# The softmax shift by four 32x32 tiles of TensorE in place of one 128x128 multiplication

## The chip, the cores and the metric

The kernel runs on one core of a Trainium2 chip. The metric is the device time of one execution in microseconds (us). The kernel before took 1034.91 us, the median of 3 runs (1034.66 to 1037.26). TensorE is called PE here, its weight loads PEld, VectorE DVE, ScalarE ACT, GpSimd POOL.

## The reference

The model is one layer of four parts over 32 sequences of 256 tokens with 128 features. Each part is a residual on a layer norm:

```
x = x + attn_a(layernorm(x))      # 16 heads of 8, window of 32 keys, q and k RMS-normed, biases
x = x + ffn(layernorm(x))         # FP4 quantised in blocks of 16, 128 -> 352 -> 128, silu gate
x = x + attn_b(layernorm(x))      # one causal head of 128
x = x + ffn(layernorm(x))         # the same FFN again
```

The change is inside the softmax of attn_a:

```
allowed = (i[None, :] <= i[:, None]) & (i[:, None] - i[None, :] < 32)
scores  = where(allowed, einsum('bhqd,bhkd->bhqk', q, k) * scale, -inf)
attn    = softmax(scores, axis=-1)          # exp(scores - row maximum) / sum
out     = einsum('bhqk,bhkd->bhqd', attn, v)
```

## The kernel before

Everything is float32, and one sequence has two tiles (i = 0, 1) of 128 tokens. The program is a software pipeline: in turn t (37 turns in all), attention a's projections work on sequence t, its scores, softmax and values on t-1 (`LAG_A2`), the first FFN (c = 0) on t-2, attention b on t-3 and the second FFN (c = 1) on t-4. Each engine has a function `turn` in which the steps of all of these stand in an order written by hand; PE's is at L1250. Semaphores named in `done[...]` join the engines. Nothing reorders steps at run time: a step that waits holds back all that is behind it on its engine.

For the windowed attention, each block of 32 queries (j = 0 to 3 within a tile) needs only a window of 64 keys. The scores of a tile of 128 queries lie in two PSUM banks, `ps_s[0]` and `ps_s[1]`. A bank holds 128 partitions (4 query blocks of 32) by 512 columns (8 heads by 64 keys), so that row p has eight row maxima, one per head.

- `scores(i, part)` (L1067) writes the additive mask and then q times k, in 32x32 tiles of the PE array: the rows of the array are those of a head group g, its columns those of query block j. Each of its calls makes 8 mask matmuls and 8 q-k matmuls of 256 columns; a float32 matmul runs as two passes, so the trace counts 16 of the latter. The matmuls with the same g go to the same PSUM bank, into its four strips of 32 partitions.
- `smax` (L765) on DVE reduces a bank to the negated row maxima `mx`, and two small DVE steps split them into two bfloat16 parts, `mx1` and `mx2`.
- `shift(i, b)` (L1092) on PE adds the negated maxima to the bank by two matmuls with the bfloat16 identity `identb` as the stationary operand. Each head's maximum is broadcast over its 64 columns. There are four shifts in a turn: (0,0), (0,1), (1,0), (1,1).
- `exp` (L493) on ACT reads the shifted bank and writes `probs`; `probs_transpose` (L1100) and `values` (L1110) on PE follow. `values` works in column tiles of 128x32 of the array.

PE's neighbours of the four shifts, in the order of the program: `x_transpose(0)`, **shift(0,0)**, `gate(0,0)`; then `up(0,1)`, **shift(0,1)**, `values(0,0)`; then `gate(1,1)`, **shift(1,0)**, `b_scores`, **shift(1,1)**, `probs_transpose(1,0)`. The two numbers of `gate`, `up` and `h_transpose` are FFN and tile. `x_transpose` (L1149) puts the transposed, quantised FFN input into `ps_u`, ACT's `x_t` (L509) copies it to `f_xt`, and `gate` (L1135) needs that copy; a later gate also needs DVE's `f_g` (L877), which frees the bank `ps_g`. `b_scores` (L1215) starts and ends with a bfloat16 mask matmul of 128 columns. At the end of a turn the values go through DVE (`o_rs`, `o_n`), a transpose and a projection on PE, and the residual `y_in`, on which the next turn's FFN depends.

Of the kernel before, what the change touches and what calls it, by code (L numbers as in the profile page):

```python
# [22 lines left out]
P = 128  # L23
QD = 32
# [68 lines left out]
def build(nc, x_dram, wq, bq, wk, bk, wv, bv, wo, bo, qn_w, kn_w, W_Q, W_K, W_V, w_gate, w_up, w_down, out_dram):  # L93
# [9 lines left out]
    NJ = P // QD  # L103
    WIN = 2 * QD
# [12 lines left out]
    with ExitStack() as ctx:  # L117
        def sb(name, shape, dt=F32):
            return ctx.enter_context(nc.sbuf_tensor(name, shape, dt))

        def bank(name, dt=F32):
            return ctx.enter_context(nc.psum_tensor(name, [P, 512 if dt == F32 else 1024], dt))
# [35 lines left out]
        identb = sb("identb", [P, P], BF16)  # L158
# [32 lines left out]
        mx2 = sb("mx2", [P, TILES, G * NJ], BF16)  # L191
# [55 lines left out]
        ps_s = [bank("ps_s0"), bank("ps_s1")]  # L247
# [779 lines left out]
        def _(pe):  # L1027
            def mm(out, lhsT, rhs, start=True, stop=True):
                return pe.matmul(out, lhsT, rhs, start=start, stop=stop, skip_group_check=True)  # L1029
# [13 lines left out]
            for w in range(2):  # L1043
                for c in range(FC):
                    n = P if c < FC - 1 else FT
                    z = pe.transpose(ps_s[w][:, c * P:c * P + n], ffn_q[0:n, (w * FC + c) * P:(w * FC + c) * P + D],
                                     ident[0:n, 0:n])
                z.then_inc(setup_pe, 1)
            for c in range(FC):
                n = P if c < FC - 1 else FT  # L1050
                z = pe.transpose(ps_pt[0:n, c * P:c * P + D], ffn_q[:, 2 * FC * P + c * P:2 * FC * P + c * P + n], ident[:])
# [40 lines left out]
            def shift(T, i, b):  # L1092

                T.wait(done["mx2"], LAG_A2, 2 * TILES, 2 * i + b + 1)
                for m in (mx1, mx2):
                    z = mm(ps_s[b][:], identb[:], m[:, i, 8 * b:8 * b + 8].unsqueeze(2).to_broadcast([P, 8, WIN]),
                           False, m is mx2)
                z.then_inc(done["s_shift"], 1)

            def probs_transpose(T, i, r):  # L1100
# [149 lines left out]
            def turn(T):  # L1250
# [17 lines left out]
                if T.on(LAG_A2): shift(T, 0, 0)  # L1268
# [6 lines left out]
                if T.on(LAG_A2): shift(T, 0, 1)  # L1275
# [12 lines left out]
                if T.on(LAG_A2): shift(T, 1, 0)  # L1288
# [35 lines left out]
```

## Time and profile before

| | |
|---|---|
| time, median of 3 runs | 1034.91 us |
| time of the profiled execution | 1034.93 us |
| its span in the trace | 1033.2 us |
| PE busy, weight loads busy | 865.3 us (84%), 598.1 us (58%) |
| DVE busy | 828.5 us (80%) |
| ACT busy | 655.3 us (63%) |
| POOL busy | 502.0 us (49%) |
| chain that ended last, by engine | PE 62%, ACT 14%, DVE 10%, issue 10% |
| the shift's matmuls on PE | 256 of 128x512, 77.0 us busy, 383 ns each |

How to read it: an instruction's busy time counts from its start to its modelled end. Matmuls overlap, so the busy times of a group add up to more than the time that PE spends on it. What a group takes of PE's time is better read from start to start: from the start of its first matmul to the start of what follows. The chain is followed back from the last instruction; a row on it sets the end.

### The profile page before, as it was taken

Reading aid. Unit: us, or ns where it says so; the run is one execution under the profiler, and the core shown is the slowest. Engines: PE = TensorE matmul, PEld = TensorE weight load, DVE = VectorE, ACT = ScalarE, POOL = GpSimd, SP = SyncE. Lnnn points to the kernel's source line nnn. Section 1 sums busy time; section 2 is a strip of 40 time slices with the busy share of each in tenths; the row PEclk is TensorE's granted clock in tenths of the full one; section 3 lists DMA queues with packets and bytes.
Section 4 is the critical chain, followed back from the end, with each engine's and each line's share of the span. In section 5 each row is a group of like instructions: output and inputs, shape, how many; then the busy total and the mean of one; then the engine's idle time right before and its main releaser. Section 6 shows DMA issues by size and latency. Waiting matters only on the chain.

```text
span 1033.2 us, 33492 instructions
## 1 busy us (share of the span) xinstructions
PE 865.3 (84%) x12145; PEld 598.1 (58%) x12145; DVE 828.5 (80%) x2886; ACT 655.3 (63%) x1506; POOL 502.0 (49%) x902
## 2 busy tenths in 40 slices
PE   0577889999888888899989889989998888898654
PEld 0345556666666666666666666666666666665443
DVE  7346788898888888889888888888988888888642
ACT  0244676677767766667767766766777676765431
POOL 4112445455555554455555555545555555544431
PEclk9978999999999999999999999999999999999876
DMA  1000001100111101100011110111001110100000
GB/s 54 16 16 3 22 28 33 33 24 16 33 33 32 33 28 33 32 31 18 24 33 32 33 32 28 33 33 34 17 23 33 32 33 28 33 28 27 21 16 16
DMA packets 42916, 28.60 MB, mean 28 GB/s; under 512 B 3648, under 2 KB 42752, under 8 KB 42752
## 3 DMA queue, kind: packets, MB, share of 16 engines
q1 hardware_dynamic: 41808, 25.91, 8.2%
q8 instruction: 98, 1.61, 0.7%
q14 instruction: 66, 0.54, 0.2%
q10 hardware_dynamic: 944, 0.54, 0.2%
HBM read 9.66 MB, written 4.19 MB: 13 GB/s over the span
## 4 chain that ended last, share of the span: by engine, by line
PE 62%; ACT 14%; DVE 10%; issue 10%; POOL 2%; DMA 1%; SPq 1%; DVEq 0%; POOLq 0%; ACTq 0%
PE ps_s L1029 9%; PE ps_m L1029 9%; PE ps_g L1029 9%; PE ps_x L1029 7%; PE ps_u L1029 7%; PE ps_a L1029 7%; PE ps_pt L1107 6%; PE ps_x L1161 3%; ACT v_win L471 3%; ACT f_ht L471 3%; ACT k_st L548 2%; ACT f_hlift L501 2%; ACT a_xn L524 2%; PE ps_u L1154 1%; DVE f_bn L649 1%
## 5 line engine op out<-in xcount | busy, mean ns | idle before, releaser
L429 POOL TENSOR_TENSOR f_hq<-f_hr,h_short 128x352 f32<-128x352 f32 x128 | 100.7, 787 | 154.7 <-DVE f_hr L674 154.7
L421 POOL TENSOR_TENSOR f_hs<-f_h,h_inv 128x704 f32<-128x704 f32 x64 | 88.8, 1388 | 175.9 <-DVE h_inv L851 175.9
L1029 PE MATMUL ps_x<-wd_t,f_ht 128*128 128x128 f32 x768 | 120.4, 295 | 16.8 <-ACT f_ht L471 16.8
L1029 PEld LDWEIGHTS ps_x<-wd_t,f_ht 128*128 128x128 f32 x768 | 101.6, 197 | 45.9 <-ACT f_ht L471 26.0
L471 ACT ACTIVATE probs_t<-ps_pt 128x512 f32<-128x512 f32 x128 | 76.1, 595 | 63.1 <-PE ps_pt L1107 63.1
L1029 PE MATMUL ps_g<-wgu_t,f_xt 128*128 128x352 f32 x256 | 104.8, 491 | 2.3 <-ACT f_xt L471 0.5
L1029 PE MATMUL ps_u<-wgu_t,f_xt 128*128 128x352 f32 x256 | 98.9, 468 | 0.0
L496 ACT ACTIVATE probs<-ps_s 128x512 f32<-128x512 f32 x128 | 76.5, 598 | 27.3 <-PE ps_s L1029 25.7
L768 DVE TENSOR_REDUCE mx<-ps_s 128x8 f32<-128x512 f32 x128 | 84.5, 681 | 6.5 <-PE ps_s L1029 6.5
L1161 PE MATMUL ps_x<-ident,f_hq 128*128 128x128 f32 x384 | 69.1, 291 | 24.2 <-POOL f_hq L429 14.1
L471 ACT ACTIVATE f_ht<-ps_x 128x384 f32<-128x384 f32 x128 | 63.9, 499 | 34.2 <-PE ps_x L1161 31.4
L1107 PE MATMUL ps_pt<-ident,probs 128*128 128x128 f32 x512 | 79.9, 279 | 3.7 <-ACT probs_t L471 2.6
L1029 PE MATMUL ps_s<-mx,identb 128*128 128x512 bf16 x256 | 77.0, 383 | 4.1 <-DVE mx L779 4.0
L524 ACT ACTIVATE f_xn<-y_in,f_nb,f_rstd 128x128 f32<-128x128 f32 x128 | 56.2, 486 | 38.2 <-issue 27.9
L877 DVE SCALAR_TENSOR_TENSOR f_g<-f_tanh,ps_g 128x352 f32<-128x352 f32 x128 | 65.4, 511 | 17.7 <-ACT f_tanh L491 15.8
L1107 PEld LDWEIGHTS ps_pt<-ident,probs 128*128 128x128 f32 x512 | 58.0, 142 | 37.1 <-ACT probs L496 17.0
L1029 PE MATMUL ps_s<-k_st,q_t 32*32 32x256 f32 x2048 | 79.4, 378 | 0.0
L1161 PEld LDWEIGHTS ps_x<-ident,f_hq 128*128 128x128 f32 x384 | 45.5, 146 | 57.9 <-issue 39.8
L885 DVE TENSOR_TENSOR f_h<-f_g,ps_u 128x352 f32<-128x352 f32 x128 | 66.5, 519 | 8.0 <-PE ps_u L1029 1.8
L491 ACT ACTIVATE f_tanh<-ps_g 128x352 f32<-128x352 f32 x128 | 59.6, 466 | 20.2 <-PE ps_g L1029 17.3
L671 DVE SCALAR_TENSOR_TENSOR f_hu<-f_hlift,f_hs 128x704 f32<-128x704 bf16 x64 | 57.1, 891 | 10.4 <-ACT f_hlift L501 10.0
L1029 PEld LDWEIGHTS ps_g<-wgu_t,f_xt 128*128 128x128 f32 x256 | 41.7, 194 | 33.5 <-ACT f_xt L471 18.3
(184 smaller groups left out, 2232.8 us busy)
## 6 DMA issues: line engine op xcount, KB each, us to landing
f_res<-y_in SPq DMA_DIRECT2D x64, 128.0 KB, 2.0
x_ln<-in_L_attn_a_x_dram SPq DMA_DIRECT2D x32, 128.0 KB, 2.3
x_res<-in_L_attn_a_x_dram SPq DMA_DIRECT2D x32, 128.0 KB, 2.8
b_res<-y_out SPq DMA_DIRECT2D x32, 128.0 KB, 2.2
out_dram<-y_out SPq DMA_DIRECT2D x32, 128.0 KB, 1.8
ffn_raw<-in_L_ffn_w_down_dram ACTq DMA_DIRECT2D x1, 176.0 KB, 6.3
ffn_raw<-in_L_ffn_w_gate_dram ACTq DMA_DIRECT2D x2, 64.0 KB, 4.7
ffn_raw<-in_L_ffn_w_up_dram ACTq DMA_DIRECT2D x2, 64.0 KB, 5.5
```

The lines of the kernel that those rows point to most:

```text
L421: pool.tensor_tensor(f_hs[:, c].rearrange("p (b k) -> p b k", k=FP4_BLOCK), f_h[:, c].rearrange("p i (b k) -> p (i b) k", k=FP4_BLOCK), h_ ...
L429: pool.tensor_tensor(f_hq[:, c, i, 0:FF].rearrange("p (b k) -> p b k", k=FP4_BLOCK), f_hr[:, c, i * FF:i * FF + FF].rearrange("p (b k) -> ...
L471: return act.activation(out, in_, ACT.Copy)
L491: act.activation(f_tanh[:, c, i], ps_g[:, 0:FF], ACT.Tanh).then_inc(done[f"f_tanh_{c}"], 1)
L496: act.activation(probs[:, i, b], ps_s[b][:], ACT.Exp).then_inc(done["p"], 1)
L524: z = act.activation(out[:, i], x[:, i], ACT.Identity, bias=nb[:, i:i + 1], scale=rstd[:, i:i + 1])
L768: dve.tensor_reduce(mx[:, i, b * 8:b * 8 + 8], ps_s[b][:].rearrange("p (a c) -> p a c", c=WIN), AX, ALU.max, negate=True).then_inc(done["m ...
L877: dve.scalar_tensor_tensor(f_g[:, c, i], f_tanh[:, c, i], 1.0, ps_g[:, 0:FF], ALU.add, ALU.mult).then_inc(done[f"f_g_{c}"], 1)
L885: dve.tensor_tensor(f_h[:, c, i], f_g[:, c, i], ps_u[:, 0:FF], ALU.mult).then_inc(done[f"f_h_{c}"], 1)
L1029: return pe.matmul(out, lhsT, rhs, start=start, stop=stop, skip_group_check=True)
L1107: z = pe.transpose(ps_pt[:, a * P:a * P + P], probs[:, i, r, a * P:a * P + P], ident[:])
L1161: z = pe.transpose(ps_x[:, k * P:k * P + P], f_hq[:, c, i, k * P:k * P + P], ident[:])
```

## The change

The shift adds the same values to the same PSUM bank, but each 128x128 matmul becomes four, one for each 32x32 tile on the diagonal of the array (rows 32j to 32j+31 of the array, columns 32j to 32j+31). The identity has nothing off its diagonal blocks. Each of the four streams 512 columns on 32 partitions and writes its own strip of 32 partitions of the same bank. The order is mx1 for j = 0 to 3, then mx2 for j = 0 to 3; the semaphore is raised by the last.

```diff
                 T.wait(done["mx2"], LAG_A2, 2 * TILES, 2 * i + b + 1)
                 for m in (mx1, mx2):
-                    z = mm(ps_s[b][:], identb[:], m[:, i, 8 * b:8 * b + 8].unsqueeze(2).to_broadcast([P, 8, WIN]),
-                           False, m is mx2)
+                    for j in range(NJ):
+                        rows = slice(QD * j, QD * j + QD)
+                        z = mm(ps_s[b][rows, :], identb[rows, rows],
+                               m[rows, i, 8 * b:8 * b + 8].unsqueeze(2).to_broadcast([QD, 8, WIN]), False, m is mx2)
                 z.then_inc(done["s_shift"], 1)
```

A shift then has 8 matmuls and 8 weight loads where it had 2 and 2. Nothing else changes its place. On PE, in the second half of a turn from `up(1,0)` to the second `probs_transpose` after it, the program before reads (each row: line, operation, output and inputs, partitions x columns written, count):

```order
L1029 MATMUL ps_u<-wgu_t,f_xt 128x352
L1029 MATMUL ps_g<-wgu_t,f_xt 128x352
L1029 MATMUL ps_s<-mx,identb 128x512 x2
L1029 MATMUL ps_m<-tri_mask,identb 128x128
L1029 MATMUL ps_m<-b_xt,b_tv 128x128
L1029 MATMUL ps_m<-b_xt,b_tv 128x256
L1029 MATMUL ps_m<-tri_mask,identb 128x128
L1029 MATMUL ps_s<-mx,identb 128x512 x2
L1107 MATMUL ps_pt<-ident,probs 128x128 x4
L1029 MATMUL ps_u<-wgu_t,f_xt 128x352
```

The same stretch of PE's program after the change (the lines below the edit are two higher):

```order
L1029 MATMUL ps_u<-wgu_t,f_xt 128x352
L1029 MATMUL ps_g<-wgu_t,f_xt 128x352
L1029 MATMUL ps_s<-mx,identb 32x512 x8
L1029 MATMUL ps_m<-tri_mask,identb 128x128
L1029 MATMUL ps_m<-b_xt,b_tv 128x128
L1029 MATMUL ps_m<-b_xt,b_tv 128x256
L1029 MATMUL ps_m<-tri_mask,identb 128x128
L1029 MATMUL ps_s<-mx,identb 32x512 x8
L1109 MATMUL ps_pt<-ident,probs 128x128 x4
L1029 MATMUL ps_u<-wgu_t,f_xt 128x352
```

Both shifts of this stretch stay where they were, between matmuls that use the whole array.

## Rows read from the trace of the kernel before

**Rows 1.** Busy time by stretch, one turn: PE, PEld, DVE, ACT, POOL, PEclk, DMA, GB/s.

```profile
499.65:528.55 28.90, 25.96 (x381) 18.14 (x379) 25.03 (x89) 20.30 (x48) 15.38 (x29) 1.00 0.10 29
```

**Rows 2.** Chain that ended last, in order of time: start us, us, what.

```profile
500.19 0.94 PE ps_x L1029 x6
...
518.24 0.63 PE ps_a L1029 x32
518.89 0.37 DVE o_rs L924
...
529.09 0.94 PE ps_x L1029 x6
```

**Rows 3.** Waits of PE from 100 to 900 us: total us, times, longest us.

```profile
PE ps_m L1029 <- DVE y_in L918: 29.6, 28, 1.6
PE ps_a L1238 <- DVE o_n L941: 28.8, 28, 1.2
...
PE ps_s L1029 <- DVE mx L779: 1.0, 1, 1.0
```

**Rows 4.** Timeline of PE, start us, us, engine line op out<-in: first half of the turn.

```profile
502.04 0.38 PE L1154 MATMUL ps_u<-ident,f_xq 128*128 128x128 f32 x2
502.26 0.59 PE L1029 MATMUL ps_s<-mx,identb 128*128 128x512 bf16 x2
502.90 0.86 PE L1029 MATMUL ps_g<-wgu_t,f_xt 128*128 128x352 f32 x2
503.59 0.61 PE L1107 MATMUL ps_pt<-ident,probs 128*128 128x128 f32 x4
...
504.63 0.49 PE L1161 MATMUL ps_x<-ident,f_hq 128*128 128x128 f32 x3
505.13 0.83 PE L1029 MATMUL ps_g<-wgu_t,f_xt 128*128 128x352 f32 x2
...
506.40 0.59 PE L1029 MATMUL ps_s<-mx,identb 128*128 128x512 bf16 x2
506.93 0.45 PE L1029 MATMUL ps_a<-v_win,probs_t 128*32 128x18 f32 x32
```

**Rows 5.** Timeline of PE, the middle of the turn, around the scores.

```profile
508.30 0.38 PE L1154 MATMUL ps_u<-ident,f_xq 128*128 128x128 f32 x2
508.61 0.30 PE L1029 MATMUL ps_s<-win_mask,identb 32*32 32x256 bf16 x8
508.73 0.61 PE L1029 MATMUL ps_s<-k_st,q_t 32*32 32x256 f32 x16
509.27 0.55 PE L1161 MATMUL ps_x<-ident,f_hq 128*128 128x128 f32 x3
...
511.01 0.66 PE L1107 MATMUL ps_pt<-ident,probs 128*128 128x128 f32 x4
511.50 0.60 PE L1029 MATMUL ps_m<-b_xt,wqk_b 128*128 128x256 f32 x2
511.94 0.61 PE L1029 MATMUL ps_m<-w_v_b,b_xt 128*128 128x128 f32 x4
```

**Rows 6.** Timeline of PE, around the third shift and behind the fourth.

```profile
513.57 0.59 PE L1029 MATMUL ps_s<-mx,identb 128*128 128x512 bf16 x2
514.00 0.22 PE L1029 MATMUL ps_m<-tri_mask,identb 128*128 128x128 bf16 x1
...
515.25 0.60 PE L1107 MATMUL ps_pt<-ident,probs 128*128 128x128 f32 x4
515.69 0.76 PE L1029 MATMUL ps_u<-wgu_t,f_xt 128*128 128x352 f32 x2
```

**Rows 7.** Timeline of all engines behind the first shift: what PE waits for there.

```profile
502.89 0.30 PEld L1029 LDWEIGHTS ps_g<-wgu_t,f_xt 128*128 128x128 f32 x2 [0.54 <-ACT f_xt L471]
...
503.54 0.42 PEld L1107 LDWEIGHTS ps_pt<-ident,probs 128*128 128x128 f32 x4 [0.35 <-ACT probs L496]
...
504.49 0.49 DVE L877 SCALAR_TENSOR_TENSOR f_g<-f_tanh,ps_g 128x352 f32<-128x352 f32 x1
```

## The prediction

> **What bounds the kernel now.** I read the chain of waits first, then PE's waits, then the timeline of one turn. In the chain the reader sees that from 500.19 us to 518.87 us every piece is a PE piece, that then DVE's `o_rs` takes over from the last `values`, and that the same `ps_x` step comes round 28.90 us later [rows 2]. So about 18.7 us of a 28.9 us turn are PE's, one matmul behind the other. The rest of the turn (518.9 to 529.1) passes through DVE and ACT, but it starts at the end of those PE pieces. In PE's list of waits the large ones all lie in that second part: 28.8 us on `o_n` and 29.6 us on `y_in` in 28 turns. The shift's own wait for `mx` is 1.0 us, once [rows 3]. DVE is nearly as busy as PE, 25.03 of 28.90 us, and PE's clock is at its full 2.4 GHz (granted 1.00) through the turn [rows 1]. All four shifts lie in the PE part, so what they take from start to start, beyond any slack next to them, is paid once in every turn.
>
> **The streaming: no change.** Before, a shift takes 0.43 us from start to start (513.57 to 514.00): two matmuls of 512 columns at 0.215 us [rows 6]. After, it has 8 matmuls in 4 tiles. How tiles behave is seen in the scores. Eight mask matmuls of 256 columns in eight different tiles take 0.12 us together (508.61 to 508.73), where one behind the other they would need 8 x 0.107 = 0.86 us, so they run side by side [rows 5]. The q-k matmuls, two passes in each of eight tiles, take 0.54 us (508.73 to 509.27). The two passes of a whole-array matmul of the same 256 columns take 0.44 us (511.50 to 511.94) [rows 5]. The second pass's weights are thus loaded under the first. So I take the streaming as 0.43 us again, with mx2's weights loaded under mx1. Issue is no bound: 32 matmuls with their loads go out in 0.38 us for `values` (busy 0.45, [rows 4]), 12 ns each, and a shift gets 6 more of each.
>
> **Going into tiles: 0.09 us.** The same two transposes take 0.22 us in front of a whole-array matmul (502.04 to 502.26, [rows 4]) and 0.31 us in front of the first mask matmul in a tile (508.30 to 508.61, [rows 5]).
>
> **Coming out of tiles: 0.10 us.** That is the 0.54 us of the q-k tiles against 0.44 us, above. A little of it is the staggered start of the tiles, which a shift has too.
>
> **The first whole-array weights after tiles: 0.05 us.** Four transposes take 0.49 us right behind tiles (511.01 to 511.50, [rows 5]) and 0.44 us in a run of whole-array work (515.25 to 515.69, [rows 6]). Their first weights were not loaded ahead.
>
> The Trainium skill (TensorEngine Tiling (Array Packing), Key Properties) says that a change of the tiling mode drains the array, whereas going to another tile of the same mode does not. The rows agree, with 0.09 and 0.10 us at a change. By a rule without a drain, the sum below would be zero.
>
> **The four places.**
> - shift(0,1), between `up` and `values`. Before, there is a change of form behind it already: 506.40 to 506.93 is 0.53, not 0.43 us [rows 4]. After, one going in is added, and the one going out is between tiles of 32 columns; I take it as the same 0.10. **+0.09.**
> - shift(1,0), between `gate` and `b_scores`: in 0.09, out 0.10, and behind it a short bfloat16 mask matmul (514.00, [rows 6]) whose own late load is not shown. I bound it by 0 and the 0.05 of the transposes and take 0.03. **+0.22.**
> - shift(1,1), between `b_scores` and `probs_transpose`: 0.09 + 0.10 + 0.05. **+0.24.**
> - shift(0,0), between `x_transpose` and `gate`: 0.19 more. But here PE stands still anyway: 502.26 to 502.90 is 0.64 us for 0.43 us of work, because the gate's weights wait for ACT's `f_xt` [rows 4, 7]. `f_xt` hangs on the transpose in front of the shift, not on the shift. 0.21 us of slack covers 0.19. What remains is exp(0,0), which starts 0.1 us later, and `probs_transpose` with it, whose weights wait for `probs` at 503.54 [rows 7]. That delay is met by a second slack: three transposes at 504.63 need 0.33 us, but the gate behind them starts 0.50 us later (505.13) because it waits for DVE's `f_g`, 504.49 to 504.98 [rows 4, 7]. 0.17 us covers 0.1. **0**, and if either cover is gone, up to 0.1 (the sum below would be 3 us higher).
>
> **Sum.** 0 + 0.09 + 0.22 + 0.24 = 0.55 us a turn. Attention a's softmax runs in 32 turns. In the last 29 of them all five stages are filled, as in the turn read: 29 x 0.55 = 16.0 us. In the first three, later shifts wait for `mx` or stand alone, so I take half: 3 x 0.27 = 0.8 us. The profiled execution took 1034.93 us (span 1033.2), practically the median of 1034.91. Forecast: 1034.9 + 16.8 = **1051.7 us**, 1.6% slower. Other engines gain nothing: no output is smaller, and exp, smax and the copies read what they read before. What is late next is `o_rs`, then everything down to the next turn's FFN, since DVE waits for the last `values` [rows 2].
>
> The forecast's own range: with 0.08 for each change and nothing for late weights, 0.08 + 0.16 + 0.16 = 0.40, or 12 us: 1047. With 0.11, late loads of 0.10 and 0.1 us left over from shift(0,0), 0.1 + 0.11 + 0.32 + 0.32 = 0.85, or 26 us: 1061.
>
> **Rivals.**
> - *The four tiles don't run side by side.* In the scores, matmuls with different rows of the array go to different banks; the four new ones come from four different row groups and all write one bank, which no row here shows. If each had to wait for the last, a shift would be 8 x 0.215 = 1.72 us, 1.29 more. Four times that and the 0.55 above, less nothing to speak of, is 5.7 us a turn, x 32 = 182: about 1217 us. For it: nothing in the trace. Against it: matmuls of one bank in different strips do run together among the eight masks [rows 5]. The Trainium skill (TensorEngine Tiling (Array Packing), Gotcha 1: PSUM Pressure) says that different row tiles cannot access the same PSUM bank at once, and leaves it to software. Taken as something the chip enforces, the time would be this rival's; the scores neither show nor deny it.
> - *mx2's weights are not loaded under mx1*, since both use the same tile. Then a shift has another gap of about 0.1 us inside it; shift(0,0) outgrows its slack by 0.08. 0.55 + 0.3 + 0.08 = 0.93, x 29, plus 1.4: 1063 us. Against it: the two q-k passes, also in the same tile, show no such gap.
> - *Not slower.* The 0.09 us in front of the masks is not the tile form's price but that of a wait: the first load at each of the places read also carries a semaphore wait, which keeps it from being issued ahead. A shift's load is issued ahead in spite of its wait, so this rival asks that PE, which has the shift's operands long before (one `mx` wait in 28 turns, [rows 3]), slides into the tiles without a gap and out of them likewise. Then a shift stays at 0.43 us and the time at 1035 us. It decides if the gap into and out of a shift is below 0.01 us. If small weight loads let neighbours move up, by at most the 0.02 us that this could be, four times in 32 turns, it is 1032 us. Against it: whole-array steps that also carry waits follow each other without a gap, as `b_scores` does behind the shift [rows 6].
>
> **How the numbers follow.** Forecast 0.80, side by side fails 0.07, weights late 0.07, not slower 0.06 (4 in it within 0.3% and 2 faster). 0.3%, 3 us, is about what a measurement of this kernel can tell from no change. The predicted time is the forecast's, 1051.7. The range for 8 in 10 is 1046 to 1062: the forecast's own ends, a microsecond added at both, with only the lowest part of the late-weights case in it. Faster 0.02, same 0.04, slower 0.94.
>
> **What would show it.** In the profile after: 1024 matmuls `ps_s<-mx,identb` 32*32 32x512; four starts within some 0.02 us and the next four 0.21 us later; `gate(1,1)` to the shift 0.09 longer; from shift(1,0) to `b_scores` about 0.54 instead of 0.43 us; gate(0,0) still held by `f_xt`, gate(0,1) by `f_g`; a turn of 29.45 us; granted clock still 1.00. It is wrong if the starts lie 0.2 us apart (first rival), if two groups lie 0.3 us apart (second), or if the changes cost nothing (third). It is wrong in size if the delay of about 0.1 us from shift(0,0) is still there at gate(0,1), or if part of the 0.55 us is swallowed before `o_rs`.

## The result

The changed kernel takes **1051.12 us** (median of 4 runs, 1049.58 to 1053.61), the kernel before 1034.79 us in the runs shared with it. The ratio is 1.016 with a 95% interval of 1.0126 to 1.0194. Timed a second time it is 1053.39 us against 1037.18 us, a ratio of 1.0163 (1.0129 to 1.0198). The forecast was 1051.7 us and slower by 1.6%.

The page of the changed kernel: busy time by engine, and the clock that was granted to PE in 40 slices of the span of 1051.9 us.

```profile
PE 888.7 (84%) x12913; PEld 587.4 (56%) x12913; DVE 837.2 (80%) x2886; ACT 658.4 (63%) x1506; POOL 501.8 (48%) x902
...
PEclk9997999999999999999999999999999999999876
...
L1029 PE MATMUL ps_s<-mx,identb 32*32 32x512 bf16 x1024 | 80.0, 389 | 3.7 <-DVE mx L779 3.6
```

1024 matmuls in tiles have taken the place of 256. Their mean is 389 ns, for 383 ns before, though each has a quarter of the rows and of the columns of the array: the time follows the 512 columns that are streamed through it.

Timeline of PE in one turn of the changed kernel: start us, us, engine line operation. It answers to [rows 4 to 6].

```profile
512.82 0.38 PE L1156 MATMUL ps_u<-ident,f_xq 128*128 128x128 f32 x2
513.13 0.61 PE L1029 MATMUL ps_s<-mx,identb 32*32 32x512 bf16 x8
513.68 0.86 PE L1029 MATMUL ps_g<-wgu_t,f_xt 128*128 128x352 f32 x2
514.45 0.66 PE L1109 MATMUL ps_pt<-ident,probs 128*128 128x128 f32 x4
...
515.53 0.49 PE L1163 MATMUL ps_x<-ident,f_hq 128*128 128x128 f32 x3
515.92 0.83 PE L1029 MATMUL ps_g<-wgu_t,f_xt 128*128 128x352 f32 x2
...
517.29 0.61 PE L1029 MATMUL ps_s<-mx,identb 32*32 32x512 bf16 x8
517.83 0.45 PE L1029 MATMUL ps_a<-v_win,probs_t 128*32 128x18 f32 x32
...
523.88 0.76 PE L1029 MATMUL ps_g<-wgu_t,f_xt 128*128 128x352 f32 x2
524.56 0.61 PE L1029 MATMUL ps_s<-mx,identb 32*32 32x512 bf16 x8
525.10 0.23 PE L1029 MATMUL ps_m<-tri_mask,identb 128*128 128x128 bf16 x1
525.17 0.87 PE L1029 MATMUL ps_m<-b_xt,b_tv 128*128 128x128 f32 x4
525.88 0.22 PE L1029 MATMUL ps_m<-tri_mask,identb 128*128 128x128 bf16 x1
526.03 0.61 PE L1029 MATMUL ps_s<-mx,identb 32*32 32x512 bf16 x8
526.57 0.65 PE L1109 MATMUL ps_pt<-ident,probs 128*128 128x128 f32 x4
527.06 0.76 PE L1029 MATMUL ps_u<-wgu_t,f_xt 128*128 128x352 f32 x2
```

The eight matmuls of a shift are 0.54 us from start to start (524.56 to 525.10), for 0.43 before [rows 6]. In front of them 0.09 us more go by: 0.31 for 0.22 us behind the transposes (512.82 to 513.13), 0.15 us behind the mask matmul (525.88 to 526.03) where the trace before has 0.06 (514.76 to 514.82, below). Behind the fourth shift the transposes take 0.49 for 0.44 us (526.57 to 527.06). The gate of (0,0) still starts 0.86 us after the transposes in front of the shift, as before (502.04 to 502.90, [rows 4]). And the transposes at 515.53 now lead to the gate in 0.39 us, where they took 0.50 [rows 4]: the wait for `f_g` has swallowed the lateness of the first shift.

Around the fourth shift, with the weight loads (PEld), the timeline of the kernel before reads:

```profile
514.76 0.22 PE L1029 MATMUL ps_m<-tri_mask,identb 128*128 128x128 bf16 x1
514.76 0.15 PEld L1029 LDWEIGHTS ps_s<-mx,identb 128*128 128x128 bf16 x2
514.82 0.59 PE L1029 MATMUL ps_s<-mx,identb 128*128 128x512 bf16 x2
515.04 0.57 PEld L1107 LDWEIGHTS ps_pt<-ident,probs 128*128 128x128 f32 x4
...
515.25 0.60 PE L1107 MATMUL ps_pt<-ident,probs 128*128 128x128 f32 x4
```

and that of the changed kernel:

```profile
526.03 0.12 PEld L1029 LDWEIGHTS ps_s<-mx,identb 32*32 32x32 bf16 x8 [0.26 <-issue]
...
526.57 0.42 PEld L1109 LDWEIGHTS ps_pt<-ident,probs 128*128 128x128 f32 x4 [0.42 <-issue]
526.57 0.65 PE L1109 MATMUL ps_pt<-ident,probs 128*128 128x128 f32 x4
```

Before, the first weights of the transposes start to load 0.21 us ahead of their matmul. Behind tiles they start together with it: these are the late weights of the prediction. The shift's own first weights are late too: before, they load 0.06 us ahead of its matmul, in tiles together with it (526.03). So the 0.09 us of the way in contain a late load, and no run shows how much else is in them.

What the turns say is firmer than one row. I took the distance between the first `x_transpose` of one turn and of the next, in 23 full turns of each profile, and its median:

| kernel | median turn, us | against before, us |
|---|---|---|
| before, two profiles | 28.689 and 28.686 | |
| changed, two profiles | 29.206 and 29.206 | +0.517 |
| only shift(0,0) in tiles, two profiles | 28.662 and 28.669 | -0.02 |
| tiles of 128 rows x 32 columns | 29.108 | +0.419 |
| changed, b_scores behind both shifts | 28.945 | +0.256 |
| before, b_scores behind both shifts | 28.684 | 0.00 |
| changed, tile by tile | 29.233 | +0.544 |
| before, scores calls joined | 29.880 | +1.19 |
| changed, h_max behind o_rs | 29.819, the turns at full clock | +1.13 |

A median is safe only where the turns form one group. In the last row they form two: over 27 turns, 13 are of 29.4 to 29.8 us and 14 of 31.2 to 31.8 (experiment 7).

Matched step by step, the medians of the starts within a turn give, for the changed kernel against before: in front of a shift 94 ns each; the shift itself 110 ns, twice, and 15 ns in front of `values`, where a change of form was paid already; the late weights 55 ns behind the fourth shift and 11 ns behind the third. The shift's own 110 ns are 89 for the way out of the tiles and some 20 for the staggered starts of two groups of four. These add up to 583 ns by the end of the fourth shift's transposes. Of the first shift's lateness 2 to 4 ns are left at the gate of (0,1).

### The profile page after: what moved, and what is told of

It is laid out like the page before. It is cut to its first block, busy times and chain, and to the rows that moved or that the text cites. A ratio compares the mean times of both kernels' runs of the same rounds, so it can differ in the third digit from the quotient of the medians.

```text
span 1051.9 us, 35028 instructions
## 1 busy us (share of the span) xinstructions
PE 888.7 (84%) x12913; PEld 587.4 (56%) x12913; DVE 837.2 (80%) x2886; ACT 658.4 (63%) x1506; POOL 501.8 (48%) x902
## 2 busy tenths in 40 slices
DMA packets 42922, 28.69 MB, mean 27 GB/s; under 512 B 3648, under 2 KB 42752, under 8 KB 42752
## 4 chain that ended last, share of the span: by engine, by line
PE 64%; ACT 14%; DVE 10%; issue 9%; POOL 2%; DMA 1%; SPq 0%; DVEq 0%; POOLq 0%; ACTq 0%
PE ps_s L1029 11%; PE ps_m L1029 9%; PE ps_g L1029 8%; PE ps_x L1029 7%; PE ps_u L1029 7%; PE ps_pt L1109 7%; PE ps_a L1029 7%; ACT v_win L471 3%; PE ps_x L1163 3%; ACT f_ht L471 3%; ACT k_st L548 2%; ACT f_hlift L501 2%; ACT a_xn L524 2%; DVE f_bn L649 1%; PE ps_u L1156 1%
## 5 line engine op out<-in xcount | busy, mean ns | idle before, releaser
L1163 PE MATMUL ps_x<-ident,f_hq 128*128 128x128 f32 x384 | 69.2, 291 | 24.1 <-POOL f_hq L429 14.1
L1109 PE MATMUL ps_pt<-ident,probs 128*128 128x128 f32 x512 | 84.7, 289 | 3.4 <-ACT probs_t L471 2.5
L1029 PE MATMUL ps_s<-mx,identb 32*32 32x512 bf16 x1024 | 80.0, 389 | 3.7 <-DVE mx L779 3.6
L438 POOL TENSOR_TENSOR qk_n<-qk_c,rs_y 128x512 f32<-128x512 f32 x32 | 34.5, 1078 | 59.0 <-DVE rs_y L817 59.0
```

Source lines behind the costliest of these rows:

```text
L1109: z = pe.transpose(ps_pt[:, a * P:a * P + P], probs[:, i, r, a * P:a * P + P], ident[:])
L1163: z = pe.transpose(ps_x[:, k * P:k * P + P], f_hq[:, c, i, k * P:k * P + P], ident[:])
```

## The experiments

**1. Only the first shift in tiles: is its price covered?**

```diff
-                for m in (mx1, mx2):
-                    z = mm(ps_s[b][:], identb[:], ...)
+                if i == 0 and b == 0:
+                    for m in (mx1, mx2):
+                        for j in range(NJ):
+                            rows = slice(QD * j, QD * j + QD)
+                            z = mm(ps_s[b][rows, :], identb[rows, rows], ...)
+                else:
+                    for m in (mx1, mx2):
+                        z = mm(ps_s[b][:], identb[:], ...)
```

> Only shift(0,0) is done in tiles, the other three as before. Cover theory: the changes of form at this place (0.09 us in, 0.11 us out with the staggered starts) hide under the wait for f_xt, and the later exp under the wait for f_g, so the gate of (0,1) starts where it did, the median turn stays at 28.69 us and the time at 1035 us (within 3 us, mostly from when the clock rises in the first turns). Rival, the delay leaks on: 0.1 us a turn is 1038 us, the full 0.20 us is 1041 us.

Measured: 1033.89 us, ratio 0.9958 (0.9937 to 0.9978), median turn 28.662 us. `probs_transpose` starts 0.07 us late, `up` behind it 0.12 us late, and the gate of (0,1) 0.006 us early. So the cover is there and complete. The ratio was lower than I had expected, so I ran it again with the same edit:

> Only shift(0,0) in tiles, again: its first timing gave a ratio of 0.996 to the kernel before, with a median turn of 28.66 us against 28.69. Theory, its cost is covered and nothing is gained: a ratio of 0.999 to 1.001 in runs shared with the kernel before. Rival, the later exp keeps something out of another's way and 0.03 us a turn are real: 1 us, a ratio of 0.999 that these runs can't tell; 0.996 again would mean a gain that the median turn doesn't show.

Measured: 1035.85 us, ratio 0.998 (0.996 to 1.000), median turn 28.669 us. The median turn gains only 0.02 us, and it hides something. The 27 turns behind the third took 773.2 and 773.3 us together, while both profiles of the kernel before have 776.3, so the mean turn is 0.11 us shorter. Two things are in this. The kernel before has three long turns in either profile (29.7, 29.0 and 29.7 us, with longer waits for `y_in` and for `a_xn`), of which one (29.7 us) is in the first of these two profiles and none in the second. And short turns, below 28.62 us, are 14 and 10 of 27 here, for 7 and 4 before; DVE's `o_rs` starts at most 0.31 us after the last `values` matmul begins in 13 and 10 of 26 turns here, for 8 of 26 and 5 of 27 before. Why that is so stays open. Both ratios lie below 1 as well, so with the first shift alone in tiles the kernel may be some 3 us faster; that isn't the shift's own cost, which is covered.

**2. Column tiles: does the change of form cost, or the 32 rows?**

```diff
-                        z = mm(ps_s[b][rows, :], identb[rows, rows],
-                               m[rows, i, 8 * b:8 * b + 8]....to_broadcast([QD, 8, WIN]), False, m is mx2)
+                        z = mm(ps_s[b][rows, :], identb[:, rows],
+                               m[:, i, 8 * b:8 * b + 8]....to_broadcast([P, 8, WIN]), False, m is mx2)
```

> All four shifts in tiles of 128 rows x 32 columns (the form that values uses), weights identb[:, 32 columns], all 128 partitions streamed in each. Theory of a price per change of form: into shift(1,0) and shift(1,1) 0.09 us each, out 0.10 to 0.11 us each, 0.06 us of late weights; at shift(0,1) no change of form is left between the shift and values, so 0.31 us from its last matmul to values becomes about 0.22 us and the place costs only about 0.02 us. Sum 0.50 us less the 0.07 given back at the turn's end, 0.43 us a turn: 1048 us. Rival, only tiles of 32 rows cost: 1035 us. Rival, four column tiles that stream 128 partitions each can't run side by side: 1.29 us more for each shift, about 1200 us.

Measured: 1051.45 us, ratio 1.0119 (1.009 to 1.0148), median turn 29.108 us, 0.42 over the kernel before for the 0.43 expected. The time is 3.5 us above the 1048 expected, in rounds in which the kernel before took 1036.97 us. Timeline of PE, second and third shift:

```profile
517.31 0.62 PE L1029 MATMUL ps_s<-mx,identb 128*32 128x512 bf16 x8
517.75 0.44 PE L1029 MATMUL ps_a<-v_win,probs_t 128*32 128x18 f32 x32
...
524.47 0.61 PE L1029 MATMUL ps_s<-mx,identb 128*32 128x512 bf16 x8
525.02 0.23 PE L1029 MATMUL ps_m<-tri_mask,identb 128*128 128x128 bf16 x1
```

In front of `values`, which has the same form, the shift takes 0.44 us; in front of a whole-array matmul 0.55. The same eight matmuls cost 0.11 us more only where the form changes behind them. In the step-by-step comparison this place comes out 0.006 us dearer than the kernel before, the fourth shift as in the tiles of 32 rows. The rival that only 32 rows cost has fallen, and so has the one that column tiles can't stream together.

**3. The two shifts of tile 1 side by side, in tiles and, as a control, in the whole array.**

```diff
                 if T.on(LAG_A2): shift(T, 1, 0)
-                if T.on(LAG_B): b_scores(T)
                 if T.on(LAG_A2): shift(T, 1, 1)
+                if T.on(LAG_B): b_scores(T)
```

> The changed kernel with b_scores moved behind shift(1,1), so that both shifts of tile 1 stand side by side in the same form. Theory of a price per change of form: one change in and one out fall away, 0.09 + 0.11 + 0.01 = 0.21 us a turn, in 30 turns 6 us: 1045 us. Rival, the price belongs to each tiled shift wherever it stands: 1051 us.

> The kernel before with the same move of b_scores, as the control of the run with the two tiled shifts side by side. Its shifts use the whole array, so the move saves no change of form: 1035 us, within 1 us of the kernel before. If it is faster too, the order itself helps and the tiles have nothing to do with it.

Measured in tiles: 1043.50 us, ratio to before 1.0059 (1.0038 to 1.0079), median turn 28.945 us, 0.26 less than the changed kernel. Timeline of PE there:

```profile
545.55 1.04 PE L1029 MATMUL ps_s<-mx,identb 32*32 32x512 bf16 x16
546.53 0.23 PE L1029 MATMUL ps_m<-tri_mask,identb 128*128 128x128 bf16 x1
546.59 0.87 PE L1029 MATMUL ps_m<-b_xt,b_tv 128*128 128x128 f32 x4
```

Sixteen tiled matmuls take 0.98 us from start to start, two shifts apart took 2 x 0.54 and another way in. I had expected 0.21; the 0.05 more are the late weights of `probs_transpose`, which now stand behind a whole-array matmul. Control: median turn 28.684 us, no change. Its time was 1040.0 us, with a ratio of 1.0018 (0.9999 to 1.0036), which is not clear of 1; in its profile the time ahead of the first full turn is long (below). The price thus belongs to the change of form and not to a tiled shift.

**4. The other order within a shift.** The same eight matmuls, for each tile first mx1, then mx2:

```diff
-                for m in (mx1, mx2):
-                    for j in range(NJ):
-                        rows = slice(QD * j, QD * j + QD)
+                for j in range(NJ):
+                    rows = slice(QD * j, QD * j + QD)
+                    for m in (mx1, mx2):
```

> The changed kernel with the same eight matmuls of a shift in the other order: for each tile first mx1, then mx2. Theory, a tile's second matmul waits for its first and nothing starts ahead of it: starts at 0, 0.216 (mx2 of tile 0 with mx1 of tile 1), 0.43, 0.65 and 0.86 us, so a shift takes about 0.87 + 0.31 = 1.17 us from start to start instead of 0.54, 0.63 more; at shift(0,0) no slack is left for it. 2.5 us a turn more than the changed kernel: about 1130 us. Rival, the array runs the firsts of all four tiles and then the seconds, as the trace shows for the two passes of the q-k matmuls: as the changed kernel, 1051 us.

Measured: 1057.13 us in one run, median turn 29.233 us, 0.03 over the changed kernel instead of 2.5. My expectation was wrong and the rival right. The rows of the third shift in it:

```profile
527.35 0.62 PE L1029 MATMUL ps_s<-mx,identb 32*32 32x512 bf16 x8
527.90 0.23 PE L1029 MATMUL ps_m<-tri_mask,identb 128*128 128x128 bf16 x1
```

0.55 us, for 0.54 in the changed kernel. Singly, four matmuls start 6.6 ns apart and the other four from 226 ns on. The trace doesn't name the tile of a matmul, but each tile has two of 0.216 us to stream, and all eight fit into 0.55 us only if all four tiles have begun at once. So the second matmul of a tile waits for its own tile only; matmuls of other tiles that stand behind it start ahead of it. The steps keep their order at run time, but the matmuls within such a step need not.

**5. Can the kernel before save changes of form?** Its scores calls go in and out of tiles four times a turn. Here each two calls stand side by side:

```diff
                 if T.on(LAG_A2): scores(T, 0, 0)
-                if T1.on(LAG_F[0]): down(T1, 0, 0)
                 if T.on(LAG_A2): scores(T, 0, 1)
+                if T1.on(LAG_F[0]): down(T1, 0, 0)
...
-                if T.on(LAG_A2): scores(T, 1, 0)
                 if T1.on(LAG_F[1]): h_transpose(T1, 1, 1)
                 if T.on(LAG_F[1]): gate(T, 1, 0)
+                if T.on(LAG_A2): scores(T, 1, 0)
                 if T.on(LAG_A2): scores(T, 1, 1)
```

> The kernel before (whole-array shifts) with each pair of scores calls side by side: scores(0,1) directly behind scores(0,0) and scores(1,0) directly in front of scores(1,1). Theory of a price per change of form: for each pair one change in (0.09), one out (0.09) and late weights (0.05 to 0.10) fall away, 0.25 us; against it the second call waits for the end of the first one's last matmul (its modelled 0.37 us instead of 0.22 us of streaming, and a semaphore), 0.15 to 0.2 us. Net 0.05 to 0.1 us a pair, 0.1 to 0.2 us a turn: a median turn of 28.5 to 28.6 us for 28.69, the time 3 to 6 us below the kernel before. Rival, the wait for the half eats all of it, or smax comes too late: no change or 1 to 3 us slower.

Measured: 1070.75 us, ratio 1.0347 (1.0311 to 1.0383), median turn 1.19 us longer. Both my forecast and its rival's size were wrong. Timeline of PE there:

```profile
513.48 0.61 PE L1029 MATMUL ps_s<-k_st,q_t 32*32 32x256 f32 x16
514.25 0.30 PE L1029 MATMUL ps_s<-win_mask,identb 32*32 32x256 bf16 x8 [0.15 <-PE ps_s L1029]
```

Waits of PE in the same kernel from 100 to 900 us (total us, times, longest us):

```profile
PE ps_x L1161 <- DVE y_out L894: 12.8, 27, 0.5
...
PE ps_s L1029 <- PE ps_s L1029: 8.0, 53, 0.2
```

The second call waits for the first: 0.77 us from the q-k matmuls to the next masks, where a way out to other work takes 0.54 [rows 5]. That is twice 0.23 us a turn, about what the saved changes were worth. And the steps that had stood between the calls now wait themselves, as `h_transpose` does for `y_out` (12.8 us in all, a wait that the kernel before had hidden). I did not take the remainder of the 1.19 us apart. Work between the calls covered more than its changes of form cost.

**6. Again before and after, for the first turns.**

> The changed kernel again, for a narrower ratio, and for when the clock first rises in another execution. By the median turns of the two profiles (29.21 for 28.69 us) over 30 turns and the last turns, 15 to 16 us over the kernel before, a ratio of 1.015. If the 4.3 us that the profile of after had lost ahead of the first full turn belongs to the tiles, the first transposed FFN input comes at 78.7 us again and the ratio is 1.018 or more; if it belongs to when the clock rises, it comes between 74.4 and 79.2 us whatever the kernel.

> The kernel before, timed against itself: a ratio of 1.000 whose interval shows what such a comparison can tell, and a second profile of it. By the theory that the time ahead of the first full turn depends on when the clock first rises and not on the shift's form, the first transposed FFN input comes anywhere between 74.4 and 79.2 us; if it came at 74.4 us again and the changed kernel's had come at 76.4 and 78.7, the tiles would still be a candidate. Median turn 28.69 us again.

Measured: the changed kernel as given above; the kernel before against itself 1.0003 (0.9982 to 1.0025). In the second profiles the first transposed FFN input comes at 76.35 us (changed) and at 79.17 us (before), in the first ones at 78.67 and 74.38. So this is not the tiles'. The first scores of the program, in the timeline of PE in the first profile of before and then in the second profile of the same kernel:

```profile
45.11 0.30 PE L1029 MATMUL ps_s<-win_mask,identb 32*32 32x256 bf16 x8
45.23 0.61 PE L1029 MATMUL ps_s<-k_st,q_t 32*32 32x256 f32 x16
45.99 0.30 PE L1029 MATMUL ps_s<-win_mask,identb 32*32 32x256 bf16 x8 [0.15 <-PE ps_s L1029]
```

```profile
45.13 0.41 PE L1029 MATMUL ps_s<-win_mask,identb 32*32 32x256 bf16 x8
45.31 1.08 PE L1029 MATMUL ps_s<-k_st,q_t 32*32 32x256 f32 x16
46.55 0.41 PE L1029 MATMUL ps_s<-win_mask,identb 32*32 32x256 bf16 x8 [0.15 <-PE ps_s L1029]
```

The same instructions at the same moment run at 2.4 GHz in one execution and at 1.2 GHz in the other, by their times (0.61 and 1.08 us). The trace records the first rise of the clock at 45.0 us in one and at 71.6 us in the other. In the twelve profiles of this study it lies between 44.9 and 71.6 us. The five where it lies above 66 us, in five different kernels, have the first FFN input at 78.65 to 79.19 us; the others at 73.98 to 77.75. The span of the second profile of before is 1039.2 us for 1033.2 in the first, with the same median turn.

**7. What gives 0.07 us back at the end of the turn?** The 0.58 us have become about 0.51 us by the time that PE takes up `qk_n`, and 0.52 us at the end of the turn. The difference lies between the start of the last `values` matmul and DVE's `o_rs`: 0.26 us in 6 of 21 turns of the kernel before, about 0.39 to 0.42 us in nearly all others; in the changed kernel 0.26 us in 5 of 21 and 0.32 to 0.36 us in the rest. In the longer ones `o_rs` starts about 0.1 us behind the end of POOL's `qk_n` in both kernels, but also 0.45 us behind the end of DVE's own `h_max`. To part the two, `h_max` was put behind `o_rs`:

```diff
-                if T.on(LAG_F[1]): h_max(T, 1)
                 if T.on(LAG_A2): o_sums(T)
+                if T.on(LAG_F[1]): h_max(T, 1)
```

> The changed kernel with DVE's h_max of the second FFN moved from in front of o_rs to directly behind it, to see what holds o_rs in most turns for 0.32 to 0.35 us after the last values matmul where 0.26 us are seen in the others. Theory, it is POOL's qk_n, which runs at that moment: o_rs still starts 0.09 to 0.11 us after qk_n's end in most turns, or earlier only at 0.26 us after the last values. Rival, it is DVE's own h_max in front (0.45 us from its end): then o_rs starts 0.26 us after the last values in every turn. The turn as a whole gets about 0.4 us longer, since h_max (0.88 us) then stands in the path to o_n and filled a wait of 0.45 us before.

Measured: `o_rs` starts 0.26 us after the last `values` in 5 of 20 turns and 0.33 to 0.35 us after it in the others, which is 0.10 to 0.12 us behind `qk_n`'s end. `h_max` in front of it is not the cause. Two rows of this kernel:

```profile
548.16 1.08 POOL L438 TENSOR_TENSOR qk_n<-qk_c,rs_y 128x512 f32<-128x512 f32 x1 [1.12 <-DVE rs_y L817]
...
549.27 0.36 DVE L924 RECIPROCAL o_rs<-ps_a 128x32 f32<-128x32 f32 x1 [1.19 <-PE ps_a L1029]
```

That `qk_n` holds `o_rs` back fits three kernels, but no run moved `qk_n` itself, so it is likely and not shown. It fits the gain: in the changed kernel `values` ends 0.58 us later, `qk_n` only 0.51, so that more of it is over when `o_rs` could start. It doesn't explain the turns at 0.26 us: in them `o_rs` starts 0.04 us ahead of `qk_n`'s end in the kernel before, and 0.03 us behind it in the changed one.

The run's time, 1096.47 us, has another part, which I had not expected. Busy time of the same kernel in two neighbouring stretches (columns as in [rows 1]):

```profile
578.00:581.50 3.50, 1.69 (x90) 1.26 (x79) 2.38 (x9) 1.23 (x5) 0.97 (x1) 1.00 0.49 151
581.50:585.00 3.50, 3.50 (x18) 3.44 (x19) 0.80 (x3) 2.10 (x6) 2.13 (x2) 0.51 0.15 41
```

PE waits 1.7 us for `o_n` here, where the kernel before waits at most 1.2 us [rows 3], is busy for 1.69 of 3.50 us, and is then granted half its clock. From 100 to 900 us this happens twelve times. The turns without it are 0.61 us longer than those of the changed kernel, for the 0.4 expected, the others 2 to 2.6 us; the mean turn is 1.5 us longer.

## Why the prediction was right, and where it was not

- **What bounds the kernel.** Right. Every 0.1 us put into PE's unbroken stretch came out at its end, to the hundredth: in the step-by-step comparison, from the second shift on, the steps between the shifts keep their distances within 3 ns, but for the late weights. The turn that the forecast was read from, 28.90 us, is 0.2 us above the median turn of 28.69; its "turn of 29.45 us" is thus too long by as much, and 29.21 was measured, while the sum doesn't use it.
- **Streaming side by side, mx2's weights under mx1.** Right, with a little more stagger: the second group starts 0.226 us behind the first, each of four within 0.01 us. The serial rival (1217 us) and the rival of late second weights (1063 us) fall with the row of 0.54 us.
- **A change of form costs 0.09 in and 0.10 out.** Right: 0.094 and 0.089, with 0.02 of stagger on top of the latter. Experiments 2 and 3 show that it is the change that costs, which the drain in the Trainium skill (TensorEngine Tiling (Array Packing), Key Properties) says too. The rival that stayed at 1035 us falls.
- **The four places.** 0, +0.09, +0.22, +0.24 were forecast; 0, +0.11, +0.21 and +0.26 were measured. In the second and the fourth the stagger was left out or put too low; in the third the late mask weights were put at 0.03 and are 0.01. Sum 0.583 for 0.55.
- **The cover of shift(0,0).** Right in both its halves, and shown alone by experiment 1.
- **The step that failed** is the assumption behind the sum that all of it reaches the next turn. 0.07 us a turn, 2 us over the whole run, is given back at `o_rs`, which starts 0.32 to 0.36 us after the last `values` matmul begins in most turns, for 0.39 to 0.42 before. The prediction had named a loss on this way as something that could go wrong, but put it at nothing. What holds `o_rs` is likely POOL's `qk_n` and not shown (experiment 7).
- **The sum over the turns.** 16.8 us were forecast. The 27 turns behind the third take 788.4 and 789.0 us for 776.3 in both profiles of before, 12.1 and 12.7 us more; median by median it would be 27 x 0.517 = 14.0, and the three long turns of the kernel before are the difference. So by its full turns the change costs less than was forecast. The rest of the 18.7 us between the two first spans (1033.2 and 1051.9) is 4.3 us ahead of the first FFN input, which goes with the first rise of the clock and not with the tiles (experiment 6), 1.4 us in the next three turns and 0.9 us at the end. The second pair of profiles (1039.2 and 1053.3 us) divides its 14.1 us otherwise: 12.7 in the 27 turns, 0.2 in the three ahead of them, 2.8 us less ahead of the first FFN input and 4.0 more at the end, where its granted clock first falls at 949 us, for 978 in the first profile of the changed kernel. So start and end differ by several us from one execution to the next. That the median of the runs hit the forecast within 0.6 us is partly luck: runs of the same kernel lie up to 10 us apart.

No kernel here is clearly better than the one before; the nearest to it is that with the first shift alone in tiles, 0.4% and 0.2% below it, with the cause open. The changed kernel with its shifts side by side recovers half of the loss.

## What to carry to other kernels

Before cutting a matmul into tiles, look at what stands next to it on TensorE: here each step between the whole array and tiles of another shape cost about 0.09 us, and 0.05 us more if full float32 weights follow, while the tiles themselves saved nothing, as the time follows the columns streamed. Put steps of one tile shape side by side, unless the second waits for the first or the steps moved away lose their cover. And judge a change of 1% by the median length of a steady turn, which here repeated to 0.01 us between executions whose total times were 6 us apart, but look at the single turns and their mean too: where they form two groups, the median is one of the groups and a gain or loss between them doesn't show in it.

## What the runs showed of the hardware that was not expected

- Four matmuls from four different row groups wrote one PSUM bank at the same time without slowing each other, each into its own strip of 32 partitions (0.54 us for eight of 512 columns). The Trainium skill (TensorEngine Tiling (Array Packing), Gotcha 1: PSUM Pressure) has row tiles kept out of one bank; with disjoint strips the measurement shows no cost.
- A matmul of another tile starts ahead of one that stands before it in the program and whose tile is busy: starts 6.6 ns apart, then the second group at 226 ns (experiment 4).
- The clock's first rise lay anywhere from 44.9 to 71.6 us, in equal kernels too, and the first FFN input came up to 5 us later where it rose late. In the second profile of before the granted clock is given as 1.00 from 45 to 67 us, where matmuls run at half rate (0.41 us for masks that take 0.30): ahead of its first record the granted clock says nothing.
- A wait of 1.7 us on PE, once a turn, was followed by half the clock in 12 of some 26 turns. The waits for `o_n` of up to 1.2 us in before and after were not, nor was the one wait of 1.6 us for `y_in` [rows 3].
